# New places on a half-pair grid for the filler steps of a fused four-layer kernel, with its transforms in pieces

**Profile.** How to read it: one execution, slowest core, us unless ns; L and a number is a source line. 1 busy time by engine, 2 the same in 40 slices (tenths; PEclk the granted TensorE clock), 3 DMA queues, 4 the chain that set the end, 5 groups by cost and what they waited for, 6 DMA issues and landing times. The chain is left out here.

```text
span 23572.4 us, 334260 instructions
## 1 busy us (share of the span) xinstructions
PE 19176.7 (81%) x100834; PEld 6983.9 (30%) x100834; DVE 19255.4 (82%) x17938; ACT 15757.3 (67%) x21216; POOL 6342.5 (27%) x3909
## 2 busy tenths in 40 slices
PE   5888888888888888888888888888888888888887
PEld 1323223232232232322322323223323232233232
DVE  5888888888888888888888888888888888888887
ACT  3666667666666676666666766666666666666674
POOL 1222222222222222222222222222222222222222
PEclk8888888888888888888888888888888888898887
DMA  5544555545455455454454555544545455455452
GB/s 149 134 129 131 134 130 133 134 132 132 130 133 131 129 133 134 131 133 129 132 133 129 134 131 133 132 129 131 134 129 133 133 133 133 128 134 133 130 132 75
DMA packets 1418386, 3083.51 MB, mean 131 GB/s; under 512 B 207811, under 2 KB 786695, under 8 KB 1407858
## 3 DMA queue, kind: packets, MB, share of 16 engines
q1 hardware_dynamic: 1372146, 2992.85, 48.1%
q10 hardware_dynamic: 44032, 64.26, 1.0%
HBM read 2796.25 MB, written 221.51 MB: 128 GB/s over the span
## 5 line engine op out<-in xcount | busy, mean ns | idle before, releaser
L1556 POOL TENSOR_TENSOR drive<-du,Bb 128x784 f32<-128x784 f32 x3072 | 5685.1, 1851 | 16370.9 <-DVE drive L1220 16370.9
L586 PE MATMUL state_sum<-state,fold 128*64 128x392 f32 x24576 | 5787.5, 600 | 557.2 <-DVE state L1364 549.1
L1364 DVE TENSOR_TENSOR_SCAN state<-decay_even,drive 128x784 f32<-128x784 f32 x3072 | 5500.4, 1790 | 119.1 <-ACT decay_even L919 1.6
L1364 DVE TENSOR_TENSOR_SCAN state<-decay,drive 128x784 f32<-128x784 f32 x3072 | 5471.5, 1781 | 0.2 <-POOL drive L1556 0.2
L1220 DVE TENSOR_TENSOR prod<-state_sum,Cb 128x784 f32<-128x784 f32 x3072 | 2957.8, 963 | 2958.7 <-PE state_sum L586 2956.4
L919 ACT ACTIVATE decay_even<-delta,alog 128x784 f32<-128x784 f32 x3072 | 2810.8, 915 | 3569.0 <-DVE state L1364 3548.7
L586 PE MATMUL scan_sum<-prod,fold 128*64 128x392 f32 x12288 | 2955.7, 562 | 2040.2 <-DVE prod L1220 2040.0
L586 PE MATMUL bank<-rep,taps 120*32 120x392 f32 x30720 | 3183.3, 536 | 309.1 <-ACT image L919 203.2
L1220 DVE TENSOR_TENSOR drive<-du,Bb 128x784 f32<-128x784 f32 x3072 | 2939.1, 957 | 240.7 <-ACT t L919 144.9
L586 PEld LDWEIGHTS state_sum<-state,fold 128*64 128x64 f32 x24576 | 1747.1, 157 | 3993.5 <-issue 2605.2
L919 ACT ACTIVATE decay<-delta,alog 128x784 f32<-128x784 f32 x3072 | 2883.8, 939 | 0.8
(11 more groups left out here) (169 smaller groups left out, 17473.6 us busy)
## 6 DMA issues: line engine op xcount, KB each, us to landing
Bb<-bc_rows SPq DMA_DIRECT2D x3072, 392.0 KB, 4.3
rep<-expanded_images SPq DMA_DIRECT2D x3840, 168.0 KB
Cb<-bc_rows SPq DMA_DIRECT2D x3072, 196.0 KB, 3.6
expanded_images<-image SPq DMA_DIRECT2D x1152, 112.0 KB, 2.5
rep<-conv_in_images SPq DMA_DIRECT2D x1152, 112.0 KB, 3.8
dwo<-in_pww SPq DMA_DIRECT2D x65, 1152.0 KB, 5.7
conv_in_images<-image SPq DMA_DIRECT2D x384, 112.0 KB, 3.1
xc<-xc ACTq DMA_DIRECT2D x384, 98.0 KB, 2.8
```

The lines of the kernel that those rows point to most:

```text
L586: return pe.matmul(out, lhsT, rhs, start=start, stop=stop)
L1364: v.tensor_tensor_scan(state[:, j % STATES, :], DP[:, 0:L] if j % 2 == 0 else decay[:, j // 2 % DECAYS, :], drive[:, j % 2, :], 0.0, ALU.m ...
L1556: pool.tensor_tensor(drive[:, j % 2, :], du[:, 2 * s + r, :], Bb[:, b % BSLOTS, :], ALU.mult).then_inc(drive_r.sem, 1)
```

**Old kernel.**

- time, median of 3 runs: 23471.11 us (23461.38 to 23479.66)
- the profiled execution: 23574.18 us, span 23572.4 us, granted clock 0.88
- TensorE matmul busy: 19176.7 us (81%)
- VectorE busy: 19255.4 us (82%)
- ScalarE busy: 15757.3 us (67%)
- GpSimd busy: 6342.5 us (27%)

**Computes.**

```python
# layer 0: mixture-of-experts convolution block (per sample)
out = silu(bn(einsum('oc,bchw->bohw', exp_w, x)))             # expand 96 -> 576
out = silu(bn(depthwise_5x5(out, sum_e rw[b, e] * dw_w[e])))  # "conv"
out = out * sigmoid(silu(mean(out) @ se_w1.T + b1) @ se_w2.T + b2)
x = x + bn(pointwise(out, sum_e rw[b, e] * pw_w[e]))          # "point"
# layer 1: selective scan on group-normed x
xx, z = split(gn(x) @ W_in + b_in)                            # "proj", later the gates z
u = silu(depthwise_3x3(xx)); xl = [u, u, u reversed, u reversed]
delta = softplus((xl @ W_x)[:6] @ W_delta + b_delta)
h_t = exp(delta_t * A) * h_(t-1) + delta_t * u_t * B_t        # 16 states, 768 channels
y_t = h_t . C_t + D * u_t
x = x + (layer_norm(sum of the four directions of y) * silu(z)) @ W_out
# layer 2: t = tokens of x
h = relu(bn(ln(t) @ w1.T)); X = fft(h, over the tokens)
X = relu(real and imaginary part, each mixed by two diagonals, + bias)
t = t + bn(ifft(X).real @ w2.T)
t = t + ffn_fp8(ln(t))                                        # 96 -> 384 -> 96
# layer 3
t = t + linear_attention(ln(t)); t = t + ffn_fp8(ln(t))
```

**Patch.** The tail's scaled table of places (`tail_at`) is replaced by plain half-pair numbers: post from 2 on, mixer from 12, first feed-forward from 58, attention from 70, second feed-forward from 84 (before, after scaling: about 4.8, 15, 46.7, 62.6 and 78.5). The four cosine and sine runs of the forward transform become eight steps, and the inverse ones are cut in two steps each, sine ahead of cosine. Pointwise and `dbl` sums are cut in two. All gates go to bank T[1], one at a time, earlier and spread, and the residual is added first instead of last. The head's steps behind the convolutions, their read places and the log and exp steps of delta are placed one by one. Convolution rounds stay, but for one `expand` and the first far deltas, which swap order.

```diff
-TAIL_FROM, TAIL_TO = 15.0, 94.5
-TAIL_AT = {0: 10, 1.2: 11, 3: 12, 4: 15, 5: 16, 6: 17, 7: 18, ... 75: 93, 76: 95, 77: 95}
-def tail_at(n):
-    return TAIL_FROM + (TAIL_AT[n] - 10) * (TAIL_TO - TAIL_FROM) / 85
+MIXER_AT, FFN_AT, ATTN_AT = 12, (58, 84), 70
...
-CONV_SLOTS = (1, 2, 4, 5, 7, 8, ...
+CONV_SLOTS = (1, 2, 3, 5, 7, 8, ...
-HEAD["hidden",], HEAD["gate",], HEAD["group",], HEAD["dbl",] = slot(27), slot(28), slot(32), slot(41)
-HEAD["point", 0], HEAD["point", 1] = slot(30), slot(30) + SECOND
-for s, (a, b) in enumerate(((34, 37), (35, 38), (36, 39))):
-    HEAD["proj", s], HEAD["conv3", s] = slot(a), slot(b)
-for h in range(2):
-    for m in range(NEAR):
-        HEAD["delta", m, h] = slot(43 + m) + SECOND * h
-    HEAD["mix", h] = slot(40 + 2 * h)
-FAR = {("delta", m, h): slot(k) + SECOND * h for m, k in ((2, 3), (3, 6), (4, 16), (5, 22)) for h in range(2)}
+HEAD.update({("hidden",): 53.1, ("gate",): 54.3, ("point", 0): 57.1, ("point", 1): 60.3, ("group",): 63.1,
+             ("proj", 0): 67.1, ("proj", 1): 68.3, ("proj", 2): 69.1, ("conv3", 0): 73.1, ("conv3", 1): 75.1, ("conv3", 2): 77.1,
+             ("mix", 0): 79.1, ("mix", 1): 80.3, ("dbl",): 81.1,
+             ("delta", 0, 0): 84.3, ("delta", 0, 1): 85.1, ("delta", 1, 0): 86.3, ("delta", 1, 1): 87.1})
+FAR = {("delta", m, h): slot(k) + SECOND * h for m, k in ((2, 4), (3, 6), (4, 16), (5, 22)) for h in range(2)}
-READ = 1.8
+READ_AT = {name: at + 1.8 for name, at in HEAD.items()}
+READ_AT.update({("hidden",): 54.5, ("proj", 0): 68.5, ...})
+LOG_AT = {0: (88.6, 90.5, 91.0), 1: (88.7, 90.6, 93.0)}
...
             def gate(i, b):
                 for h in range(2):
-                    last = mm(T[1 - b % 2][64 * h:64 * h + 64, 0:HALF], winz[:, b, :], xs[:, h * HALF:(h + 1) * HALF])
+                    last = mm(T[1][64 * h:64 * h + 64, 0:HALF], winz[:, b, :], xs[:, h * HALF:(h + 1) * HALF])
                 last.then_inc(z_mm1.sem, 1)
             def post(i):
-                yield 4.8
+                yield 2
                 over_channels(T[0], ...)          # mean
-                yield 6.0
                 gate(i, 0)
+                yield 4
+                pe.wait_ge(sz_r.sem, sz_r.at(i, 1))
+                gate(i, 1)
-                yield 7.4
+                yield 5
                 over_channels(T[0], ...)          # mean of squares
-                yield 8.8
-                gate(i, 1)
-                yield 9.3
-                pe.wait_ge(sz_r.sem, sz_r.at(i, 1))
+                yield 6
+                pe.wait_ge(sz_r.sem, sz_r.at(i, 2))
                 gate(i, 2)
-                yield 11.5
+                yield 8
+                for h in range(2):                # residual first
+                    ...
+                    mm(T[h][0:C, 0:HALF], ident[0:C, 0:C], x1[:, h * HALF:(h + 1) * HALF], start=True, stop=False)
+                yield 9
                 for b in range(S3):
                     pe.wait_ge(yn_r.sem, yn_r.at(i, b + 1))
                     for h in range(2):
-                        mm(T[h][0:C, 0:HALF], wout[rows, b, :], y[rows, b, :], start=b == 0, stop=False)
-                for h in range(2):
-                    last = mm(T[h][0:C, 0:HALF], ident[0:C, 0:C], x1[:, h * HALF:(h + 1) * HALF], start=False, stop=True)
+                        last = mm(T[h][0:C, 0:HALF], wout[rows, b, :], y[rows, b, :], start=False, stop=b == S3 - 1)
...
                 for p in range(2):                # forward transform
-                    yield tail_at(12 + 2 * p)
-                    pe.wait_ge(fold_r.sem, fold_r.at(i))
                     for b, mat, src in ((0, cosm, he), (1, sinm, ho)):
-                        if p == 1:
-                            pe.wait_ge(f_r.sem, f_r.at(i, 1))
                         for a in range(2):
+                            yield 24 + 8 * p + 4 * b + a
+                            ...
                             for s in range(FQ):
                                 last = mm(...)
                 for m in range(2):                # inverse transform
-                    yield tail_at((19, 21.5)[m])
-                    for b, mat, src in ((0, cosm, fe), (1, sinm, fo)):
+                    for b, mat, src in ((1, sinm, fo), (0, cosm, fe)):
                         for s in range(FQ):
+                            if s % 2 == 0:
+                                yield ((45, 46, 42, 44), (51, 54, 48, 50))[m][2 * b + s // 2]
+                            ...
                             last = mm(...)
...
             def ffn(i, f, at):                    # on TensorE; the other engines stand half a pair behind
                 for m in range(3):
-                    yield tail_at(at + 6 + 2 * m)
+                    yield at + 4 + 2 * m
-                yield tail_at(at + 13)
+                yield at + 10
```

More of the change, by code:

```diff
@@ L103 @@
          ("conv", 4, 0), ("conv", 4, 1), ("conv", 5, 0), ("conv", 5, 1))
-CONV_SLOTS = (1, 2, 4, 5, 7, 8, 9, 10, 11, 12, 13, 14, 15, 17, 18, 19, 20, 21, 23, 24, 26)
+CONV_SLOTS = (1, 2, 3, 5, 7, 8, 9, 10, 11, 12, 13, 14, 15, 17, 18, 19, 20, 21, 23, 24, 26)
 HEAD = {name: slot(k) for name, k in zip(CONVS, CONV_SLOTS)}
-HEAD["hidden",], HEAD["gate",], HEAD["group",], HEAD["dbl",] = slot(27), slot(28), slot(32), slot(41)
-HEAD["point", 0], HEAD["point", 1] = slot(30), slot(30) + SECOND
-for s, (a, b) in enumerate(((34, 37), (35, 38), (36, 39))):
-    HEAD["proj", s], HEAD["conv3", s] = slot(a), slot(b)
-for h in range(2):
-    for m in range(NEAR):
-        HEAD["delta", m, h] = slot(43 + m) + SECOND * h
-    HEAD["mix", h] = slot(40 + 2 * h)
-FAR = {("delta", m, h): slot(k) + SECOND * h for m, k in ((2, 3), (3, 6), (4, 16), (5, 22)) for h in range(2)}
-AT = {**HEAD, **FAR}
-READ = 1.8
+HEAD.update({("hidden",): 53.1, ("gate",): 54.3, ("point", 0): 57.1, ("point", 1): 60.3, ("group",): 63.1,
[3 more added lines that the diff above has]
+FAR = {("delta", m, h): slot(k) + SECOND * h for m, k in ((2, 4), (3, 6), (4, 16), (5, 22)) for h in range(2)}
+AT = {**HEAD, **FAR}
+READ_AT = {name: at + 1.8 for name, at in HEAD.items()}
+READ_AT.update({("hidden",): 54.5, ("proj", 0): 68.5, ("proj", 1): 69.0, ("proj", 2): 70.5, ("mix", 0): 80.5, ("mix", 1): 81.0, ("dbl",): 84.5,
+                ("delta", 0, 0): 85.0, ("delta", 0, 1): 86.5, ("delta", 1, 0): 87.0, ("delta", 1, 1): 88.5})
+READ_AT.update({("delta", m, h): AT["delta", m, 0] + (1.4, 1.8)[h] for m in range(NEAR, NK) for h in range(2)})
+LOG_AT = {0: (88.6, 90.5, 91.0), 1: (88.7, 90.6, 93.0)}
+LOG_AT.update({m: (AT["delta", m, 0] + 3.4, AT["delta", m, 0] + 5.4, AT["delta", m, 0] + 6.9) for m in range(NEAR, NK)})
 KERNEL_AT = ((3, 5), (7, 9), (17, 19), (25, 27), (33, 35), (41, 43))
@@ L657, in head @@
                     for t in range(T0):
+                        if t == T0 // 2:
+                            yield AT["point", h] + (1.2, 0.8)[h]
                         last = mm(P[0:C, 0:HALF], wpw[:, t, :], dwo[:, 2 * t + h, :], start=t == 0, stop=t == T0 - 1)
@@ L686, in pre @@
                 for m in range(NK):
+                    if m == NK // 2:
+                        yield AT["dbl",] + SECOND
                     for h in range(2):
@@ L783, in mixer @@
             def mixer(i):
-                yield tail_at(0)
+                yield MIXER_AT
                 pe.wait_ge(x2_r.sem, x2_r.at(i))
-                yield from norm(i, 0, 0, x2_r, (1, 1))
+                yield from norm(i, MIXER_AT, 0, x2_r, (1, 1))
                 for p in range(2):
-                    yield tail_at(7 + 2 * p)
+                    yield (17, 20)[p]
                     pe.wait_ge(rev_r.sem, rev_r.at(i))
@@ L797, in mixer @@
                 for p in range(2):
-                    yield tail_at(12 + 2 * p)
-                    pe.wait_ge(fold_r.sem, fold_r.at(i))
                     for b, mat, src in ((0, cosm, he), (1, sinm, ho)):
-                        if p == 1:
-                            pe.wait_ge(f_r.sem, f_r.at(i, 1))
                         for a in range(2):
+                            yield 24 + 8 * p + 4 * b + a
+                            if a == 0 and p == 0 and b == 0:
+                                pe.wait_ge(fold_r.sem, fold_r.at(i))
+                            elif a == 0 and p == 1:
+                                pe.wait_ge(f_r.sem, f_r.at(i, b + 1))
                             q = 2 * p + a
@@ L809, in mixer @@
                 for m in range(2):
-                    yield tail_at((19, 21.5)[m])
-                    pe.wait_ge(pe_r.sem, pe_r.at(i))
-                    for b, mat, src in ((0, cosm, fe), (1, sinm, fo)):
-                        if m == 1:
-                            pe.wait_ge(yt_r.sem, yt_r.at(i, 1))
-                        for s in range(FQ):
+                    for b, mat, src in ((1, sinm, fo), (0, cosm, fe)):
+                        for s in range(FQ):
+                            if s % 2 == 0:
+                                yield ((45, 46, 42, 44), (51, 54, 48, 50))[m][2 * b + s // 2]
```

(120 more changed lines are left out.)

79 lines of the change are left out of this document (40 added, 39 removed), and 5 rows, old and new, of the table TAIL_AT.

**Outcome.** The edit saved 4.1% of the run time.

| | before | after |
|---|---|---|
| time, median of 4 runs | 23475.39 us | 22503.8 us (22488.6 to 22539.26) |
| ratio | | 0.9587 (0.957 to 0.9604) |
| span of the profiled execution, granted clock | 23572.4 us, 0.88 | 22503.9 us, 0.894 |

What follows compares the result with a forecast made beforehand. VectorE's floor, about 5.5 us a pair, plus its waits for TensorE's state sums. Per sample 9.7 (transforms) plus 2 (gates) less 2 (packing), net 9.7 us over 63 samples: 23471 - 611 = 22860 us, range 22450 to 23450.

Steps and rivals of the forecast that it cites:

- 9.7 us gained at the transforms: Forward and inverse transform on TensorE: cut runs, mostly in pairs without convolution, shrink waits from 13.2 to about 3.5 us.
- three lumps of 13.2 us: Product waits per sample at the transforms: 2.48 and 4.96 us at the forward halves, 5.73 us behind an inverse transform.
- The term of the packing: Feed-forward steps and attention in fewer half pairs: less slack for ScalarE and VectorE answers, charged 2 us per sample.
- The forecast's strongest rival: Packed later half: some thirty in-order steps arrive 0.5 us early, costing 15 us per sample; about 23680 us; slower 0.16.
- The term of the normalisation and gates: Slot of the normalisation's output sums: gates over three pairs and early residual sum take 2 of 3.58 us.

Runs made afterwards that it cites:

- packed tail: The kernel before the change with only the new places of the two feed-forward blocks and the attention; head, post and mixer as before: 23082.77 us, ratio 0.9838.

**Why the prediction was right, and where its sum was off.**

The forecast was 22860 us, with a range of 22450 to 23450, by three terms per sample: 9.7 us gained at the transforms, 2 gained at the normalisation and gates, 2 lost by packing the feed-forward blocks and the attention. The kernel took 22504 us, close to the lower end of the range. (A sample is run in 48 rounds, here called pairs; the places in the diff count half pairs. In each pair TensorE sums two new states and VectorE multiplies the sums, and all other work is filler between these steps.)

**The main cause is the transforms' place, and it was named.** VectorE's product waits for TensorE's state sums, and whatever filler lies ahead of them delays it. With the transforms alone put back in the changed kernel it took 23253 us, 749 us more, of the 972 gained. That is 11.9 us a sample, where 9.7 were forecast: the mechanism holds and the term was a fifth too small. (523 of the 749 us go with the halves' places, 226 with cutting them; see below.) The waits bear most of it: with the transforms put back VectorE waited 2482 us for state sums over the whole span, against 1902 with the change, which is 580 of the 749 us. In the pairs 12 to 27 it waited 23.9 us a sample before, 12.0 after, and 20.2 with the transforms put back. The term went by three lumps of 13.2 us. There are four halves, and the other half of the inverse transform cost 1.7 us too, at pair 19. And the two dearest lumps, 4.96 and 5.73 us, were not the transform's alone, as a convolution stood in the same pairs. In the kernel before, between the two runs of the transform (5.7 us) and the state sums for which VectorE waited 5.73 us, TensorE also ran:

```profile
10225.29 1.55 PE L586 MATMUL bank<-rep,taps 120*32 120x392 f32 x16
10226.78 0.88 PE L586 MATMUL scan_sum<-prod,fold 128*64 128x392 f32 x4
10227.59 1.54 PE L586 MATMUL bank<-rep,taps 120*32 120x392 f32 x16
```

**Of place and size, place counts for more.** The forecast named both. Four kernels tell them apart, all with the rest of the change:

| | in pairs with convolutions | in pairs without |
|---|---|---|
| whole halves | 23253 us (two of four; the old places) | 22730 us |
| pieces | 23360 us (14 of 16) | 22504 us (13 of 16) |

Moving whole halves out of the pairs with convolutions, with the transforms' steps on the other engines at their new places too, gives 523 us; cutting them there gives another 226. Cut, and put among the convolutions, they cost 856 us, more than the change gained at the transforms. What cutting does at the old places was not measured: the kernel with 23360 us has more of the transforms among the convolutions than the one with 23253. The reason why place counts stands in the timelines. A pair with a convolution holds 3.75 us of it (2.21 + 1.54) and 2.4 us of sums, 6.2 us in all, as much as VectorE's 5.3 to 6.4; two pieces of 1.54 us on top make 9.2 us, and the product waited 3.42 us there. In a pair without one the same pieces fit, and it waited 0.22 us. What cutting adds is less clear: only 1.1 us a sample of its 226 us (3.6 us a sample) are waits for state sums in the pairs with the transforms.

**The term of the packing had the wrong sign.** A loss of 2 us a sample was charged for the shorter distances between the steps of the feed-forward blocks and the attention. With the new places of feed-forward and attention alone, the kernel before took 23083 us against 23463 beside it (ratio 0.9838, 0.9806 to 0.987): 380 us, 6 us a sample, gained. The step that failed was to look at the distances only, and not at what the first feed-forward block was moved away from. It had begun at half pair 46.7, close behind the second half of the inverse transform (42), and ran beside the last convolution rounds and the pointwise sums; it now begins at 58. Per sample, the pairs 24 to 34 became 10.6 us shorter by that (83.2 to 72.6 us; 8 us of it are waits for state sums) and the pairs 35 to 47, where the blocks are packed now, 4.3 us longer (90.0 to 94.3 us). So the price of packing is real, and was even underrated, but it is less than half of what the move gives. The forecast's strongest rival, steps that arrive before their operands at a price of 15 us a sample, would have shown as other waits of VectorE in the pairs 28 to 47: with the change they rose from 6.6 to 9.8 us. One place makes up more than that: an attention product waits for TensorE. From the timeline of the kernel after the change, at pair 39:

```profile
10242.36 4.15 PE L575 MATMUL bank<-rep,wt 96*32 96x392 f32 x24 [3.21 <-ACT xc L920]
10243.41 1.28 ACT L914 ACT_TABLE_LOAD   x1 [1.18 <-issue]
...
10246.44 0.64 PE L575 MATMUL pair<-work,wv 97*96 97x96 f32 x2
...
10247.11 0.25 DVE L1237 TENSOR_TENSOR work<-pair,mask 96x96 f32<-96x96 f32 x1 [5.56 <-PE pair L575]
```

The attention's small product stands on TensorE behind a 3x3 convolution that itself waits 3.21 us for ScalarE to read the bank; VectorE needs the result before its scan and idles 5.56 us. This wait averages 4.84 us a sample after the change; it was not there before, and with the new places of feed-forward and attention alone it is 5.29 us.

**The term of the normalisation and gates was nothing.** Two microseconds were expected from spreading the gates over three pairs and summing the residual early. With the old transforms, the kernel with the old normalisation, gates and first mixer steps took 23239 us, and with the new ones 23253 us, a difference far inside the intervals (ratios 0.9862 to 0.9932 and 0.9859 to 0.993). The 3.6 us wait at pair 6 went, and others came: after the change the pairs 5, 7 and 9 wait 2.2, 4.5 and 1.9 us a sample, and the first twelve pairs together 10.1 us against 9.6 before. The step that failed was to subtract from one wait without asking which pair the moved matmuls would fall into. That the gates in one bank cost nothing beyond this agrees with the same runs; it was not tested by itself.

**Not in the sum: the head.** With the new places of the head added to the packed tail the kernel took 23239 us in place of 23083, so they seem to cost about 150 us; this rests on two chips.

The parts, in the order in which they were added: tail -380, head +157, post +14, transforms -749, together about -959 us, of 972 measured. They are not independent, and another order would share them out otherwise.

**Some luck is in the number.** Against the forecast's terms (611 us gained, 126 gained, 126 lost over 63 samples) packing came out 506 us better and the transforms 138 us, the gates 140 us and the head 157 us worse. Had only the good surprises come, the time would have been near 22200 us, by an estimate that adds these parts, and below the range. The range held because misses of opposite sign cancelled in part.

**What to carry to other kernels.**

Where one engine runs filler in order between the steps of a loop, add up that engine's work for each round of the loop, fillers and fixed part, and compare it with the bottleneck engine's in the same round. Move the filler from the full rounds to the ones with room first, and cut it second: moving without cutting gained 523 us here, cutting on top of it 226, and pieces put into the full rounds cost 856. A block that is moved has to be priced at both ends, at the rounds that it leaves too.

**What the hardware showed.**

A short stall of TensorE was paid twice here, as its clock fell behind it. The timeline of the kernel after the change at pair 17 (with pair 7 the largest wait for state sums that is left, 4.0 and 4.5 us a sample), and the busy time of each engine and the granted clock (PEclk) in stretches of 4 us:

```profile
10079.06 0.92 PE L575 MATMUL bank<-dwo,wdl 6*128 6x392 f32 x2 [1.55 <-ACT du L920]
10079.91 1.54 PE L575 MATMUL pair<-work,cosm 99*99 99x192 f32 x8
...
10081.39 2.88 PE L575 MATMUL state_sum<-state,fold 128*64 128x392 f32 x8
...
10084.37 0.97 DVE L1237 TENSOR_TENSOR prod<-state_sum,Cb 128x784 f32<-128x784 f32 x1 [4.24 <-PE state_sum L575]
```

```profile
10072.00:10076.00 4.00, 4.00 (x27) 1.75 (x20) 3.96 (x5) 2.98 (x4) 2.57 (x2) 1.00 0.89 289
10076.00:10080.00 4.00, 2.45 (x12) 0.96 (x11) 3.96 (x3) 2.29 (x4) 1.61 (x1) 1.00 0.92 155
10080.00:10084.00 4.00, 4.00 (x16) 1.91 (x16) 0.14 (x1) 3.96 (x6) 0.92 (x2) 0.67 0.99 181
```

TensorE waited 1.55 us for ScalarE to read a bank, at full clock; behind it the granted clock was 0.67 over 4 us, and the state sums took 2.88 us in place of 1.54, close to the ratio of the two levels of 2.4 and 1.2 GHz. So about 1.3 of the 4.24 us that the product waits are the clock's. The Trainium skill, "TensorE: Matmul & The Clock Gate", section "What's actually happening", says that the clock knows two effective levels, 1.2 and 2.4 GHz, and that recent activity decides between them; the trace agrees. The attention's wait above is a second such place: TensorE sat idle for 3.21 us, the granted clock was 0.72 in the 4 us that hold the end of this and 0.50 in the next 4, and 24 matmuls of the 3x3 convolution took 4.15 us, where 8 of them had taken 0.86 us a few us earlier. Over the whole span the mean granted clock rose from 0.88 to 0.894 with the change, and a 5x5 convolution matmul fell from 536 ns to 514 ns on average. What that is worth was not measured apart, and the two do not go with the time from kernel to kernel: with whole halves in free pairs, 226 us slower, the same matmul took 509 ns, and with the new places of feed-forward and attention alone 540 ns at a mean clock of 0.897.
